# Scatters of a mixture-of-experts stage, held back until TensorE has signalled a later unit

## The diff under test

Before the two scatters of the u-th tile GpSimd also waits until `ab_mm` has reached `u + 9`, but at most 21, which is `UNITS.index("S01")`. A count of u + 9 means that units 0 to u + 8 have been signalled; a count of 21 means that S00, the unit with index 20, has been.

```diff
             SUMS_PER_GROUP = TPG + 1
+            AHEAD = 9
             GSTEPS = 19
...
                 for u, T in enumerate(H_ORDER):
                     pool.wait_ge(rows_marked, 1 if u < FIRST_ROWS else 8)
                     pool.wait_ge(h_done, u + 1)
+                    pool.wait_ge(ab_mm, min(u + AHEAD, UNITS.index("S01")))
                     for c in range(CHOICES):
                         d = nc.gpsimd.indirect_dma_start(
```

## The computation

```python
shared = swiglu(flat @ w_in.T) @ w_out.T
p_expert = e_probs * g_prob                      # 8 experts, 2 groups of 4
topv, topi = jax.lax.top_k(p_expert, 2)
h = swiglu(flat @ w1.T)                          # 512 wide, one for all experts
for e in range(8):
    routed = routed + h * w_se[:, e:e + 1] @ w2[e].T
x = x + shared + routed
```

## Where the time went without the edit

| what | value |
| --- | --- |
| median time | 740.56 us (739.71 to 740.64) |
| profiled execution: its time | 740.27 us |
| profiled execution: its span | 738.4 us |
| TensorE busy | 731.2 us (99%) |
| VectorE busy | 458.4 us (62%) |
| ScalarE busy | 450.6 us (61%) |
| GpSimd busy | 311.6 us (42%) |
| software DMA queue | 4432 packets, 13.54 MB |

### One profiled run, no edit

How to read it: one execution, slowest core, us unless ns; L and a number is a source line. 1 busy time by engine, 2 the same in 40 slices (tenths; PEclk the granted TensorE clock), 3 DMA queues, 4 the chain that set the end, 5 groups by cost and what they waited for, 6 DMA issues and landing times. The chain is left out here.

```text
span 738.4 us, 17732 instructions
## 1 busy us (share of the span) xinstructions
PE 731.2 (99%) x6347; PEld 639.5 (87%) x6347; DVE 458.4 (62%) x943; ACT 450.6 (61%) x1489; POOL 311.6 (42%) x337
## 2 busy tenths in 40 slices
PE   8999999999999999999999999999999999999998
PEld 6888888888888888898888888888887888999996
DVE  6777767767667865564566456456867745444366
ACT  5876566665666778765566666656744533555452
POOL 2655225222423657363244236323850873554500
PEclk9999999999999999999999999999999999999999
DMA  6799600000000012000000000300050455777272
GB/s 207 240 373 214 212 1 0 0 0 0 0 0 0 30 64 81 2 29 3 1 0 28 0 0 0 114 0 1 31 228 1 158 200 188 235 210 209 100 257 85
DMA packets 35961, 64.66 MB, mean 88 GB/s; under 512 B 7972, under 2 KB 15652, under 8 KB 35332
## 3 DMA queue, kind: packets, MB, share of 16 engines
q1 hardware_dynamic: 31188, 50.17, 21.5%
q0 software_dynamic: 4432, 13.54, 5.1%
q10 hardware_dynamic: 288, 0.26, 0.1%
HBM read 38.06 MB, written 30.09 MB: 92 GB/s over the span
## 5 line engine op out<-in xcount | busy, mean ns | idle before, releaser
L566 POOL TENSOR_TENSOR prob<-prob,rsum 128x512 f32<-128x512 f32 x128 | 134.9, 1056 | 284.6 <-DVE rsum L814 284.6
L669 ACT ACTIVATE prob<-psA,nmin 128x128 f32<-128x128 f32 x256 | 92.1, 385 | 1.5
L669 ACT ACTIVATE prob<-psS,nmin 128x128 f32<-128x128 f32 x256 | 90.6, 377 | 1.9 <-DVE nmin L809 1.9
L644 ACT ACTIVATE oT_hi<-psW 128x512 fp32r<-128x512 f32 x63 | 37.5, 597 | 88.1 <-PE psW L965 88.1
L640 ACT ACTIVATE pT<-psT 128x512 f32<-128x512 f32 x64 | 38.4, 599 | 52.7 <-PE psT L951 51.8
L814 DVE RECIPROCAL rsum<-psums 128x4 f32<-128x4 f32 x128 | 22.0, 172 | 68.0 <-ACT prob L669 67.7
L965 PE MATMUL psW<-pT,v 128*64 128x128 f32 x1008 | 62.3, 276 | 0.0
L797 DVE COPY kt<-psW 128x512 f32<-128x512 f32 x57 | 39.3, 689 | 35.4 <-PE psW L156 35.3
L965 PEld LDWEIGHTS psW<-pT,v 128*64 128x64 f32 x1008 | 54.4, 137 | 6.5 <-issue 3.5
L790 DVE TENSOR_TENSOR oT_lo<-psW,oT_hi 128x512 fp32r<-128x512 f32 x63 | 43.2, 686 | 25.8 <-ACT oT_hi L644 25.8
L669 ACT ACTIVATION_READ_ACCUMULATOR prob<-psA,nmin 128x1 f32 x256 | 57.5, 225 | 0.0
(11 more groups left out here) (412 smaller groups left out, 2188.2 us busy)
## 6 DMA issues: line engine op xcount, KB each, us to landing
stage<-hs SPq DMA_DIRECT2D x39, 257.0 KB, 2.7
hs<-empty SPq DMA_DIRECT2D x1, 9984.0 KB, 34.3
w_lo<-w_raw SPq DMA_DIRECT2D x4, 1024.0 KB, 8.0
w_hi<-yt SPq DMA_DIRECT2D x4, 1024.0 KB, 9.2
stage<-ctxT SPq DMA_DIRECT2D x4, 512.0 KB, 4.4
xres<-x SPq DMA_DIRECT2D x3, 512.0 KB, 7.9
out<-xres SPq DMA_DIRECT2D x12, 128.0 KB, 1.8
stage<-wv SPq DMA_DIRECT2D x2, 512.0 KB, 4.6
```

The source lines that it names most:

```text
L566: nc.gpsimd.tensor_tensor(prob[i][:, r, :], prob[i][:, r, :], rsum[i][:, r].unsqueeze(2).broadcast_to([P, TPG, P]), ALU.mult).then_inc(pro ...
L669: e = nc.scalar.activation(prob[i][:, n, :], flat(psX[i][:])[:, n * P:(n + 1) * P], ACT.Exp, bias=nmin[i][:, n:n + 1], scale=-1.0, accum_o ...
```

## Measured

The edit hardly moved the run time (+0.18%).

The changed kernel takes 741.56 us (median of 31 runs, 740.79 to 742.27), against 740.03 us for the kernel before in the same sessions (31 runs, 739.55 to 740.91). The ratio is 1.0018, with a 95% interval of 1.0013 to 1.0024, which is 1.3 us; the two medians lie 1.5 us apart. The time lies inside the forecast range (739.7 to 742.2) and, by the ratio, just within 0.2%, but it is a real loss, and at 1.3 us it is about five times the 0.25 us that the sum had.

A forecast was written before the change was run, and what follows sets the result against it. The prediction took TensorE as the bound, busy 731.2 of 738.4 us; the last scatter 0 to 0.4 us later lengthens its exposed wait, so 740.56 + 0.25 = about 740.8 us, range 739.7 to 742.2.

The forecast's parts named there:

- the 0.25 us that the sum had: At the kernel's end: last scatter 0 to 0.4 us later, TensorE waits so much more; 740.56 + 0.25 = about 740.8 us.
- The way to the end: Scatters reach TensorE only through SyncE's load before S10's transpose; that 0.29 us wait is exposed, so delay moves the end equally.
- so this is caught up: First scatters: start over 1 us after 572.15, but pairs take about 2.6 us against units about 2.8, so the delay vanishes.
- with 0.30 us of issue it starts at about 606.9: Thirteenth pair: S00's gate opens at 606.63, so the pair starts where it did before, at 606.91.
- The 0.1 us for each wait passed: From the thirteenth pair to the last scatter: 9.32 us as before, plus perhaps 0.1 us for each of four waits.
- The strongest way to slower: Two or three of the last eight scatters stretched by VectorE up to 1.87 us; load 2.2 us later, end 742.8 us.
- The outcome named likeliest, within 0.2%: Whole kernel: time within 0.2% of before, chance 0.82; faster by over 0.2% had 0.06, slower by over 0.2% 0.12.

## Looking back

### Why the prediction was right in its place and wrong in its size

The main cause: the gates put GpSimd's row of 32 scatters, which has no gap but 0.30 us of issue anywhere, one scatter (1.28 us) behind. The last scatter starts at 617.57 us in place of 616.23, the load behind it lands later, and TensorE, which already waited for that load, waits 1.61 us in place of 0.29. The kernel loses 1.3 us: 741.56 us against 740.03, a ratio of 1.0018. With every gate one unit earlier the last scatter starts at 616.22 again and the time is 740.08 us against 740.03.

**The way to the end was right.** The prediction said that the scatters reach TensorE only through the first load in unit S10, that the wait there is already exposed, and that a later last scatter costs as much at the end. With 2.35 us of useless transposes placed before the first real one, the kernels with and without gates took 742.02 and 741.87 us, although their last scatters still differ by 1.4 us: take the exposed wait away and the loss is gone but for 0.15 us.

**The step that failed: "so this is caught up".** The first scatter was to start over 1 us late and to catch up, since a pair was put at 2.6 us and a unit at 2.8. But in the kernel before GpSimd stands idle for only 0.30 us before each of the 31 later scatters, the plain issue time. Such a row can lose a delay only where its scatters get shorter, and pacing by units does not shorten them. Nor is the row faster than the units: the 2.6 us hold only for undisturbed scatters, and in the changed kernel twelve pairs took 33.9 us (574.32 to 608.25), or 2.8 us each, as the units do. The gate of the first pair alone gave the whole loss: 741.34 us against 740.21, with the last scatter at 617.57. The delay at the start was 2.17 us. Of it 0.9 us came back by VectorE: a scatter that starts inside one of its operations with two SBUF inputs ends 0.85 us after that operation, and so the second scatter of the changed kernel ends where the third of the kernel before did (577.20 and 577.13; 1.31 us long, where the third was 1.87). What was left is exactly one scatter, and from there on every scatter meets the same operations as its follower did before.

**The term that was mis-sized: "with 0.30 us of issue it starts at about 606.9".** The 0.30 us is the gap between two scatters whose waits are long fulfilled. A scatter that a gate really holds starts 0.87 us after the end of the unit's last matmul (with the last 12 gates alone, S00: 606.84 to 607.71; S30: 595.89 to 596.76; the first pair's unit in the changed kernel: 573.32 to 574.32, 1.0 us). The prediction compared the gate's opening with the start of before, found them equal at 606.9, and called S00's gate free. With the last 12 gates alone it is not: the thirteenth pair starts 0.58 us late, the next pair's first scatter starts inside VectorE's work and takes 1.96 us, and the kernel takes 741.04 us against 740.01. In the kernel before all of the first thirteen pairs have their turn less than 0.87 us after the end of the unit that their gate would name: the first four before that end (the first at 572.15, its unit ends at 573.26), the fifth 0.86 us after it, the thirteenth 0.32 us. Each of these gates was too late for the old schedule.

**Why the parts don't add up.** The first gate alone, the other 15 alone, the last 12 alone and all 16 together each cost 1.0 to 1.5 us. Once one gate has pushed the row back by 1.28 us, the later ones open in time and hold nothing. And the size of a hold is not the size of its loss, since VectorE's operations re-time the row: 2.17 us at the first pair shrank to 1.28, and with the other 15 gates alone 0.80 us at the fourth scatter (578.23 against 577.43) grew to a full one. With the last 12 gates alone the last scatter was 1.21 us late (617.66 against 616.23, less the 0.22 us by which that whole trace is later), by another way: 0.58 us of holds and one scatter of 1.96 us; that it came out so close to one scatter is chance.

**The 0.1 us for each wait passed was wrong too.** With all 16 waits one unit earlier the scatters keep their old times to 0.02 us. An open gate costs nothing.

**The strongest way to slower was half right.** It was put on two or three stretched scatters among the last eight, with 742.8 us. In the changed kernel the last eight take 0.97 to 1.21 us each, as before, and the loss is not made there. It did show where the last 12 gates stood alone, with one scatter of 1.96 us.

**What was luck.** The time lies in the range because the range reached up to 742.2 us, not because the sum had the loss: its terms for the start and for S00's gate were both too small. The outcome named likeliest, within 0.2%, was met with a ratio of 1.0018, at its edge.

### What to carry to other kernels

Before giving an engine a wait, look at the idle time ahead of each of its instructions: where it is only the issue gap, a hold at the start of the row comes out at its end, if not in its own size: where instructions are stretched by another engine, that engine's operations set their ends (here 2.17 us became 1.28). Compare the moment at which the held instruction could start, signal and start-up included (0.87 us here for a scatter on GpSimd behind a matmul), with its turn, and not the moment of the signal. Test such waits together and with a shift of the whole set: taken out one by one, several of them can each look like the entire cause, or like none of it.

### What the runs showed that was not expected

- A scatter of 128 rows takes 0.97 us undisturbed and up to 1.96 us when it starts inside one of VectorE's operations for `wout_lo`, `w_lo` and `hid_lo`, which read two SBUF tiles. In 103 cases of nine traces it then ends 0.84 or 0.85 us after that operation; one that starts before the operation is not stretched (the scatter at 585.34 of the kernel before: 0.97 us, though `w_lo` is worked on from 585.76). Which scatter is hit depends on a shift of half a microsecond.
- TensorE's clock stayed at 1.00 through the idle time of 1.17 us in the changed kernel, and fell to 0.50 during one of 3.79 us (all gates one unit later). It was still low until about 632 us, some 6 us after the work had begun again (626.19), and that kernel took 5.1 us more than before where the last scatter had moved by 4.1 (616.23 to 620.31). The Trainium skill gives the two levels, 1.2 and 2.4 GHz, in "TensorE: Matmul & The Clock Gate", section "What's actually happening"; the 0.50 and 1.00 here agree.
- A gate that opens early enough is free: with 16 waits more, one unit earlier, the scatters start within 0.02 us of their old times.
